# Attention scores on 32-row slices of the array with unmasked keys, and front jobs dealt evenly over an image

**Profiler page.** The page is one execution under the profiler, slowest core; times in us unless marked ns, Lnnn a source line. Parts: engine busy times, 40 slices in busy tenths (PEclk is TensorE's granted clock), DMA queues, the critical chain, the costliest instruction groups (busy, mean ns, idle before and its releaser), DMA issues. The chain is left out here.

```text
span 4032.1 us, 130940 instructions
## 1 busy us (share of the span) xinstructions
PE 3755.4 (93%) x41389; PEld 2923.8 (73%) x41390; DVE 3043.7 (75%) x9139; ACT 2381.4 (59%) x5152; POOL 2447.3 (61%) x4232
## 2 busy tenths in 40 slices
PE   4999999999998869997899999999999999978887
PEld 3777777777776867775677777777777777756666
DVE  4777777777777436665688888888888888868888
ACT  3565555555556226665566666666666666655655
POOL 4888888888886542222666666666666666623332
PEclk9999999999999559999899999999999999999999
DMA  3111111111110552222000000000000000011111
GB/s 143 38 43 39 38 38 38 40 42 38 38 38 24 163 137 70 70 70 61 13 14 14 14 14 14 14 14 14 14 14 14 14 14 14 13 31 53 50 48 50
DMA packets 181225, 163.60 MB, mean 41 GB/s; under 512 B 70622, under 2 KB 165441, under 8 KB 180641
## 3 DMA queue, kind: packets, MB, share of 16 engines
q1 hardware_dynamic: 153246, 131.14, 11.2%
q0 software_dynamic: 14992, 25.98, 2.1%
q10 hardware_dynamic: 12915, 5.56, 0.5%
HBM read 103.51 MB, written 59.13 MB: 40 GB/s over the span
## 5 line engine op out<-in xcount | busy, mean ns | idle before, releaser
L590 ACT ACTIVATE a_p<-a_S 128x394 f32<-128x394 f32 (+2 forms) x2304 | 1124.6, 497 | 560.9 <-PE a_S L490 546.4
L661 DVE TENSOR_REDUCE a_nmax<-a_F 128x1 f16<-128x393 f32 (+3 forms) x2304 | 1210.1, 562 | 128.7 <-PE a_F L445 116.1
L761 POOL TENSOR_TENSOR a_k<-a_khl,sb_masks 128x197 f16<-128x197 f16 x1536 | 785.5, 511 | 25.6 <-DVE a_khl L637 23.8
L763 POOL TENSOR_SCALAR a_k<-a_khl,sb_masks 128x197 f16<-128x197 f16 x1536 | 775.8, 505 | 0.0
L488 PE MATMUL a_S<-a_q,a_k 128*128 128x197 f16 (+1 forms) x3072 | 648.4, 250 | 1.6
L490 PE MATMUL a_S<-a_q,a_k 128*128 128x197 f16 (+1 forms) x3072 | 642.1, 248 | 0.0
L800 POOL TENSOR_TENSOR a_rstd<-a_ve,a_mhalf 128x1 f32<-128x1 f32 (+1 forms) x256 | 138.7, 554 | 516.9 <-DVE a_ve L723 516.9
L502 PE MATMUL a_O<-a_p,a_v 128*32 128x197 f32 (+1 forms) x6144 | 415.5, 342 | 0.2 <-ACT a_p L590 0.2
L444 PE MATMUL a_F<-a_k,a_q 128*128 128x197 f16 (+1 forms) x1536 | 384.3, 257 | 5.6 <-POOL a_k L763 1.9
L53 PE MATMUL a_F<-a_xh,sb_attn_hi 128*128 128x197 f16 x1542 | 381.0, 254 | 7.9 <-DVE a_xh L631 4.5
L488 PEld LDWEIGHTS a_S<-a_q,a_k 128*128 128x128 f16 (+1 forms) x3072 | 324.1, 105 | 69.5 <-issue 39.8
(11 more groups left out here) (250 smaller groups left out, 10084.7 us busy)
## 6 DMA issues: line engine op xcount, KB each, us to landing
a_patch<-xp SPq DMA_DIRECT2D x64, 591.0 KB, 4.5
x_xtok<-grouped SPq DMA_DIRECT2D x36, 384.0 KB, 3.3
h<-a_h SPq DMA_DIRECT2D x128, 96.0 KB
grouped<-x_h SPq DMA_DIRECT2D x36, 288.0 KB, 2.3
rt_xtok<-h SPq DMA_DIRECT2D x33, 288.0 KB, 3.0
f_xtok<-h SPq DMA_DIRECT2D x33, 288.0 KB, 3.1
out<-f_h SPq DMA_DIRECT2D x33, 288.0 KB, 2.3
h<-a_h SPq DMA_DIRECT2D x128, 51.8 KB
```

Source lines behind the costliest of these rows:

```text
L590: nc.scalar.activation(probs[n % 2][0:m, 2 * pr:2 * pr + 2, :], S[pr][0:m, :, :], ACT.Exp, scale=scale).then_inc(probs_ready, 1)
L661: nc.vector.tensor_reduce(out=out, in_=src, op=ALU.max, axis=AX.X, negate=True).then_inc(job_read, inc)
L761: pool.tensor_tensor(kd1[:, g, h, 0:ntok], khl[:, g, 0:ntok], masks[:, C_HEAD + h:C_HEAD + h + 1].broadcast_to([P, ntok]), ALU.mult)
L763: ins = pool.tensor_scalar(kd2[:, g, h, 0:ntok], khl[:, g, 0:ntok], masks[:, C_HEADHI + h:C_HEADHI + h + 1], masks[:, C_HEADONE + h:C_HEAD ...
```

**Timings so far.**

- time of the profiled execution: 4033.93 us
- span of the trace: 4032.1 us
- PE busy, granted clock over the span: 3755.4 us (93%), 0.967
- PE weight loads busy: 2923.8 us (73%)
- VectorE busy: 3043.7 us (75%)
- ScalarE busy: 2381.4 us (59%)
- GpSimd busy: 2447.3 us (61%)
- exponentials (L590): 2304 x 497 ns
- maxima (L661): 2304 x 562 ns
- masked keys (L761, L763): 3072 x about 508 ns

**Computes.**

```python
qkv = x @ W_qkv + b_qkv            # second attention: x with 196 context tokens behind it, no bias
attn = softmax(einsum("bhnd,bhmd->bhnm", q, k) * SCALE, axis=-1)
out = einsum("bhnm,bhmd->bhnd", attn, v)
h = layernorm(h + (out @ W_out + b_out))
```

**Modification.** Keys are no longer masked. A head's scores and maxima contract over its own 32 rows of the array alone (`heads_of`), so the four heads of a group address four different row slices. Scores of a unit (4 heads in the second attention, 2 in the first) go to as many PSUM banks, both key tiles side by side, and one exponential covers the heads of the unit for one key tile. There is one such score buffer; the front jobs share the other banks (3 in the second attention, 5 in the first), and the tail jobs (`div`, `oT`, `oproj`) take banks from the same pool. GpSimd splits the tokens into float16 halves before the transposes, which become six float16 transposes in place of four float32 ones; it also makes the shifted keys and the last scaling of the norm, which VectorE did. The 16-row remainders no longer need VectorE after a transpose. The jobs are dealt anew over six units, and VectorE takes the remainder of K and Q after the job that follows it. Waits for banks go by the last user of each bank. Nothing is changed in the expert layers.

```diff
-    ktiles = [("own", 0, P), ("own", 1, T1)] + ([] if L0 else [("ctx", 0, P), ("ctx", 1, NSC - P)])
-    NK = len(ktiles)
-    SLOTS = NG * NK
+    qtiles = token_tiles(NT)
     NKEYS = NT if L0 else NT + NSC
+    NTE = NT + 1
+    U = 6
+    UB = 2 if L0 else 1
+    NBLK = U // UB
+    GBLK = NBLK // NG
+    HU = HG // UB
+    def block_keys(b):
+        own = L0 or b % 2 == 0
+        return ("own" if own else "ctx"), token_tiles(NT if own else NSC)
...
-    khl = sb(n_("khl"), [P, NG, NT], F16)
-    k1 = [sb(n_(f"k1_{i}"), [P, NG, HG, NT], F16) for i in range(2)]
-    k2 = [sb(n_(f"k2_{i}"), [P, NG, HG, NT], F16) for i in range(2)]
+    k1 = [sb(n_(f"k1_{i}"), [P, NG, NT], F16) for i in range(2)]
+    k2 = [sb(n_(f"k2_{i}"), [P, NG, NT], F16) for i in range(2)]
...
-    F = [pb(n_(f"F{i}"), [P, 512], F32) for i in range(3)]
-    S = [pb(n_(f"S{i}"), [P, 2, NT], F32) for i in range(2)]
-    O = pb(n_("O"), [P, NT], F32)
-    C = [pb(n_(f"C{i}"), [P, 512], F32) for i in range(2)]
-    qtiles = token_tiles(NT)
+    SBANKS = HU
+    FB = 7 - SBANKS
+    S = pb(n_("S"), [P, SBANKS, 512], F32)
+    O = pb(n_("O"), [P, 512], F32)
+    F = pb(n_("F"), [P, FB, 512], F32)
...
-        mx = [[("max", g, tt, pr) for tt in range(2) for pr in range(2)] for g in range(NG)]
-        a, b, c = mx
-        by_slot = [[xT, c[0], ("patches",), c[1]],
-                   [neg[1], c[2], K[0], do("divide"), K[1]],
-                   [c[3], Q[0], take("divide0"), K[2], Q[1], take("divide1"), h0[0], Q[2]],
-                   [neg[2], do("oT"), take("oT"), a[0], a[1]],
-                   [a[2], do("oproj"), take("oproj"), take("stats"), a[3], h0[1], take("spread"), b[0], V, b[1], neg[0]],
-                   [b[2], b[3], take("norm")]]
-        this_image = [*c, neg[1], neg[2]]
+        a, b, c = [[("max", g, tt, pr) for tt in range(2) for pr in range(2)] for g in range(NG)]
+        by_unit = [[patch, xT, c[2], K[0], c[3], Q[0]],
+                   [a[0], neg[2], div[0], a[1], div[1]],
+                   [a[2], h0[0], K[1], a[3], Q[1]],
+                   [b[0], oT, neg[0], h0[1], b[1]],
+                   [b[2], split_x, K[2], oproj, b[3], Q[2]],
+                   [c[0], neg[1], V, stats, c[1], spread]]
+        this_image = [*c[2:], neg[2]]
...
-        mx = [[("max", g, tt, pr) for tt in range(2) for pr in range(HG)] for g in range(NG)]
-        a, b, c = mx
-        by_slot = [[K[0], c[3], Q[0]],
-                   [neg[1], K[1], Q[1], K[2], do("divide"), c[4], c[5], take("divide0")],
-                   [c[6], c[7], take("divide1")],
-                   [V, a[0]],
-                   [a[1], neg[2], do("oT"), a[2], take("oT"), Q[2]],
-                   [xT, a[3], a[4]],
-                   [a[5], a[6], a[7]],
-                   [b[0], b[1], neg[0]],
-                   [b[2], do("oproj"), take("oproj")],
-                   [b[3], take("stats"), b[4], b[5]],
-                   [b[6], take("spread"), b[7]],
-                   [c[0], c[1], c[2], take("norm")]]
-        this_image = [*c[3:], neg[1], neg[2]]
-    jobs = [j for slot in by_slot for j in slot if j[0] not in ("do", "take", "patches")]
-    job_at = {j: n for n, j in enumerate(jobs)}
-    J = -(-len(jobs) // 3) * 3
-    splits = [j for j in jobs if j[0] in ("xT", "K", "Q", "V")]
+        a, b, c = [[("max", g, tt, h) for tt in range(2) for h in range(HG)] for g in range(NG)]
+        by_unit = [[K[0], c[4], Q[0], c[5], c[6], c[7]],
+                   [a[0], div[0], neg[2], a[1], div[1], a[2], a[3]],
+                   [a[4], K[1], a[5], Q[1], a[6], a[7]],
+                   [b[0], V, neg[0], b[1], oT, b[2], b[3]],
+                   [b[4], split_x, K[2], b[5], oproj, b[6], Q[2], b[7]],
+                   [c[0], neg[1], c[1], xT, stats, c[2], c[3], spread]]
+        this_image = [*c[4:], neg[2]]
+    def held_back(items):
+        out = list(items)
+        for job in [x for x in items if x[0] in ("K", "Q")]:
+            at = out.index(job)
+            behind = [n for n in range(at + 1, len(out)) if out[n][0] in ("max", "nmaxT", "div", "oproj")][:1]
+            if behind:
+                out.insert(behind[0], out.pop(at))
+        return out
...
+    def last_users(job, t, flags):
+        n = jobs.index(job)
+        back = lambda k: flags if k == 0 else flags_at(t - k) if isinstance(t, int) else FULL
+        found = []
+        for b in banks[n]:
+            users = [(k, jobs[m]) for k in range(3) for m in range(n - 1 if k == 0 else J - 1, -1, -1)
+                     if b in banks[m] and present(jobs[m], back(k))]
+            if users and users[0] not in found:
+                found.append(users[0])
+        return found
...
+            out += ([("scores", u)] if core else []) + js[0] + pv + sum(js[1:], [])
...
+            def halves_T(out, src, tiles):
+                b16 = out[:, 0:3 * NTE // 2].bitcast(F16)
+                for part in range(3):
+                    for tt, (t0, m) in enumerate(tiles):
+                        m = even(m)
+                        ins = nc.tensor.transpose(b16[:, part * NTE + t0:part * NTE + t0 + m],
+                                                  src[0:m, tt, part * P:part * P + P], ident16[0:m, 0:m])
+                return ins
+            def weights_by_tokens(out, xv, cols, ntok):
+                pairs = [(wh[:, 0, cols], xv[:, 0, 0:ntok]), (wl[:, 0, cols], xv[:, 0, 0:ntok]),
+                         (wh[:, 1, cols], xv[:, 1, 0:ntok]), (wl[:, 1, cols], xv[:, 1, 0:ntok]),
+                         (wh[:, 2, cols], xv[:, 2, 0:ntok])]
+                for n, (l, rr) in enumerate(pairs):
+                    ins = nc.tensor.matmul(out, l, rr, start=n == 0, stop=n == len(pairs) - 1)
...
+                        both = bank_pair(job, m)
+                        for hh in range(2):
+                            at = heads_of(2 * n + hh)
+                            ins = nc.tensor.matmul(both[:, hh, :], q1[k][at, g, t0:t0 + m], k1[k][at, g, :],
+                                                   start=True, stop=True)
                     else:
-                        nc.tensor.matmul(bank[0:m, 0:NT], q, k1[i][:, g, pr, :], start=True, stop=True)
-                        ins = nc.tensor.matmul(bank[0:m, NT:NKEYS], q, k1s[:, g, pr, :], start=True, stop=True)
+                        at = heads_of(n)
+                        nc.tensor.matmul(out[0:m, 0:NT], q1[k][at, g, t0:t0 + m], k1[k][at, g, :], start=True, stop=True)
+                        ins = nc.tensor.matmul(out[0:m, NT:NKEYS], q1[k][at, g, t0:t0 + m], k1s[at, g, :],
+                                               start=True, stop=True)
...
+                        if u % (U // NG) == 0:
+                            pe.wait_ge(job_read, read(t, ("nmaxT", g)))
+                            pe.wait_ge(k2_ready, t + cx + 1)
+                        wait(pe, probs_ready, 2 * (t * U + u))
+                        hs = [HU * (u % UB) + n for n in range(HU)]
+                        for kt, (k0, m) in enumerate(ktiles):
+                            for kk, qq in ((ka, q1[i]), (kb, q2[i])):
+                                for n, h in enumerate(hs):
+                                    at = heads_of(h)
+                                    ins = nc.tensor.matmul(S[0:m, n, kt * NT:kt * NT + NT], kk[at, g, k0:k0 + m],
+                                                           qq[at, g, :], start=kt == 0 and kk is ka,
+                                                           stop=kk is kb, skip_group_check=True)
                         ins.then_inc(scores_done, 1)
...
+                        act.wait_ge(scores_done, t * U + u + 1)
+                        wait(act, pv_done, t * NBLK + bk - 1)
+                        h0_ = HU * (u % UB)
+                        for kt, (k0, m) in enumerate(ktiles):
+                            nc.scalar.activation(probs[(i * NBLK + bk) % 2][kt][0:m, h0_:h0_ + HU, :],
+                                                 S[0:m, :, kt * NT:kt * NT + NT], ACT.Exp,
+                                                 scale=scale).then_inc(probs_ready, 1)
...
-                    nc.vector.tensor_tensor(xlo[:, 0:ntok], bank[:, 0:ntok], xhi[:, 0, 0:ntok], ALU.subtract)
-                    nc.vector.tensor_tensor(xhi[EB:P, 1, 0:ntok], bank[EB:P, ntok:2 * ntok], xhi[EB:P, 1, 0:ntok],
-                                            ALU.subtract).then_inc(job_read, inc)
...
-                    elif step[1] == "norm":
-                        dve.wait_ge(rstd_ready, 2 * t)
-                        wait_stored(t, j)
-                        for tt, (t0, m) in enumerate(qtiles):
-                            nc.vector.tensor_scalar(hout[j][0:m, tt, :], r[0:m, tt, :], mv[0:m, tt, 0:1],
-                                                    rstd[0:m, tt:tt + 1], ALU.subtract, ALU.mult).then_inc(h_ready, 1)
...
-            def mask_keys(g, t, kd1, kd2, ntok):
-                pool.wait_ge(job_read, nth(t, ("K", g)))
-                for h in range(HG):
```

(163 more changed lines are left out.)

611 lines of the change are left out of this document (273 added, 338 removed).

**Forecast.** TensorE was taken to bound both attentions, with VectorE next. Savings of 64 x 4.2 = 269 us and 64 x 3.0 = 192 us, 461 us in all, gave 3575 us; with waits 3590 us, range 3400 to 3790.

**After the run.** Slower: a run takes 2.1% more time than it did.

The kernel takes 4122.48 us (median of four runs, 4119.44 to 4124.55) against 4035.79 us before: ratio 1.0212, 95% interval 1.0194 to 1.0230. It is 2.1% slower; forecast was 3590 us.

The account below looks back on a forecast made before the run.

Parts of the forecast that it names:

- the forecast gain: Both attentions: 269 us less in the second and 192 us in the first, 461 us in all.
- Four heads on four slices overlap: Second attention's score matmuls: a quartet falls from 326 ns to 160 to 250 ns, 2 to 4 us less per image.
- 20.5 to 22 were forecast: Second attention: TensorE's need per image after the change, put at some 20.5 to 22 us.
- VectorE needs 17.6 us an image in the second attention: Second attention: VectorE falls from 20.5 to 17.6 us an image, losing transposes' remainders, the norm and small ones.
- An image takes as long as the fuller of the two engines needs, with a little for waits: 21 and 16.4 us: Pace per image: 21 us in the second attention, 16.4 us in the first, where only pairs overlap.
- The clock stays as it was: Both attentions: not stated in the prediction, whose sum has no term for TensorE's clock.
- The rival named: Both attentions: no slice overlap, TensorE waits for two exponentials per unit; 1 us more per image, 4160 us; slower 0.05.

**Why the prediction was wrong.**

The forecast was 3590 us; the kernel took 4122.5 us, 532 us more. Two causes make up the difference. The larger one, about 400 us, is why the forecast gain is missing: TensorE's work shrank, but it now pauses for other engines' results and banks and changes its array mode more often, so that an image takes 23.2 and 20.4 us even at full clock in place of the forecast 21 and 16.4 us. The smaller one, some 130 us by an estimate from the trace, turned what was left of the gain into a loss: TensorE's clock. The change leaves TensorE idle between jobs, and the granted clock then falls from its 2.4 GHz to its 1.2 GHz level: 383 us at the low level within the two attentions, against 7 us before. With discarded matmuls in three of the idle places the kernel took 4018.9 us, 104 us less and 0.3% under the time before the change (ratio 0.9967, 0.9945 to 0.9988). It issues every instruction of the change, though the second attention's sums over blocks of keys aren't kept, as the extra matmuls share their bank. With the discarded matmuls of the first attention alone, where nothing is lost, it took 4060.8 us, 62 us less.

Point by point:

- *Four heads on four slices overlap.* Right, and better than forecast. A quartet was put at 160 to 250 ns, because its weight loads were taken to go one behind the other at 63 ns each; it takes about 85 ns, and 16 matmuls end 0.52 us after the first starts. Counting each matmul's columns at 2.4 GHz (overlapping ones once, a float32 one twice), the second attention's stream fell from 21.8 to 15.6 us an image, the first's from 16.7 to 13.4 us. The saving was there: with the changes of mode below, TensorE needs 18.6 us an image in the second attention, where 20.5 to 22 were forecast.
- *VectorE needs 17.6 us an image in the second attention.* Right: 734 us for 41.3 images is 17.8 us.
- *An image takes as long as the fuller of the two engines needs, with a little for waits: 21 and 16.4 us.* This step failed first. At full clock the images take 23.2 and 20.4 us, though TensorE's stream fills only 67% and 66% of that. Changes between the full array, 32-row slices and 32-column slices cost about 0.096 us each; there are 32 an image in the second attention where there were 24, and 25 in the first where there were 12, so they take 3.0 and 2.4 us (2.3 and 1.2 before). The rest is 4.6 and 4.5 us, where it was about 1.1 and 1.4. Of it, 3.9 us an image in each attention are pauses of over 30 ns (0.2 and 0.8 before), of engines that each keep a fixed order: VectorE waited 160 us in 1000 for maxima, and TensorE for banks that VectorE or ScalarE had yet to read. In the second attention 2.5 us of the pauses end right behind VectorE's last reading of a bank. Two things changed there together: TensorE had been the engine that was always behind, and the tail jobs, which had banks of their own, now share the three of the front jobs. With five banks and scores two heads at a time these pauses were gone, but 3.0 us an image of pauses behind the exponentials came instead, and the kernel took 4436.8 us at a clock of 0.73 in the second attention.
- *One such wait can be named.* In the first attention the K projection stood 1.5 us an image for ScalarE's copy of the token halves, which comes behind a conversion of 1.18 us. With the conversion behind the copy the wait fell from 57.5 to 21.6 us, but at full clock an image gained only 0.4 us: other waits took its place. No single handoff explains the loss.
- *The clock stays as it was.* It wasn't a term of the sum at all, a step that failed too, and this decided the sign. Low clock added about 1 us an image in each attention: with 14 discarded matmuls in the one wait of the first attention its 184 us at the low level became none, and an image went from 21.5 to 20.5 us. Fitting the images to the time that each spent at the low level, 0.35 us is lost per us there in both attentions, some 130 us of the 4117.6 us span; without that, by this estimate, the change would be about 1% faster than the kernel before: at full clock an image is 2.0 us shorter in the second attention, but still 1.0 us longer in the first.
- *The rival named was that slices don't overlap and the single score buffer makes TensorE wait for the exponentials.* Its sign came true by another mechanism: the slices do overlap, and the listed waits ahead of the scores are only 7.1 us in 1000. That buffer does bind once the banks do not, as in the kernel with five banks.

Longer waits go with a lower clock. With VectorE taking the K and Q remainders at once and not a job later, it waited 231 us in 1000 for ScalarE, the granted clock fell to 0.62 in the second attention, and the kernel took 4758.7 us. The Trainium skill, page "TensorE: Matmul & The Clock Gate", section "A second HAM failure mode: psum-queue depth-cycling", describes the like for another kernel: TensorE pauses often between groups of matmuls while banks go round, and the clock moves between its two levels. This trace agrees, with 199 us at the low level in the second attention, where the longest listed wait of TensorE in 1000 us was 0.5 us.

What stays open: how fast the second attention would be with neither limit, since five job banks and four score banks don't fit beside the output's (seven are shared between jobs and scores), and what makes the clock fall in one image and not in the next. The kernel with five banks has pauses of up to 1.1 us ahead of its scores, which fits its lower clock, but no run with those pauses filled was made.

**What to carry to other kernels.**

When an engine that was full gets faster, don't take the next busiest engine's time as the new pace: walk the order of jobs once and ask at each handoff which result, and which free bank, was there only because the old bottleneck came late. On TensorE add what a clock at its lower level would cost; a kernel that ran at full clock because it was never idle can lose more by short pauses than it saves in matmuls, and filling a pause with matmuls that are thrown away shows in one run whether that is the cause. Row slices are worth most in long bursts, since each change to and from them cost about 0.1 us here.

**What the runs showed of the hardware.**

- Matmuls on four 32-row slices of the array, each with its own weights and 197 columns, take together what one takes within a burst: about 85 ns a quartet, weight loads hidden.
- Going from full array to slices or from row slices to column slices adds about 0.096 us; within the full array the next matmul starts 3 ns after the columns of the last at the median, also where it has a semaphore wait before it.
- Where TensorE stood for another engine, in most places it started 55 to 58 ns (median) after the end of that engine's instruction, the same to 1 ns from image to image.
- The same code falls to the low clock more or less often: 25.0, 24.4 and 23.8 us an image in three kernels whose second attention is the same, and 4016.6 to 4079.8 us with a granted clock of 0.941 to 0.917 in ten executions of one kernel.
